# Scatter by batch without waits between experts, an experts' scan without GpSimd, and packed samples for the attention sums

## What was changed

In `attention_sums`, GpSimd copies a tile's samples to a contiguous buffer, and TensorE reads that. The keys and values have four buffers where they had two, and VectorE works on tile t-3 before t-5.

```diff
-                    nc.tensor.matmul(pxc[slot % 2][:], g["cen"][:], x[:, slot % 2, :, KS // 2::KS],
+                    nc.tensor.matmul(pxc[slot % 2][:], g["cen"][:], xp[:, slot % 2], start=True, stop=True
...
+        def _(pool):
+                    pool.wait_ge(x_in[slot % 2], turn * (8 * 16) + 16 * (slot // 2 + 1))
+                    wait(pool, centered, t - 1)
+                    nc.gpsimd.tensor_copy(xp[:, slot % 2].rearrange("p (r w) -> p r w", r=rows),
+                                          x[:, slot % 2, :, KS // 2::KS]).then_inc(packed, 1)
...
-                if at := locate(r, k, 5, tiles):      # kf, ahead of the biased kv of lag 3
...
-                    wait(dve, summed, t - 1)
+                    wait(dve, summed, t - 3)
...
+                if at := locate(r, k, 5, tiles):      # kf, now after it
```

```diff
+                    v.tensor_tensor(
+                        line(x3, slot).rearrange("p (j w i) -> p w j i", w=WINDOWS, i=WIN),
+                        rr[:, half, :, slot % SUP].rearrange("p w (i j) -> p w j i", j=ROWS),
+                        up[:, slot % 2].rearrange("p a (w v) o -> p w a (v o)", w=WINDOWS), ALU.add
...
+                    a(v25[:, slot % 2], vv[:, slot % 2], ACT.Copy, scale=0.25).then_inc(v25_ready, 1)
...
-                    mm(pvar[slot % 2][:], g["ones"][:], sq[:, slot % 2], start=True, stop=True).then_inc(var_ready, 1)
+                    for h, of in enumerate((slot - HALF, slot)):
+                        m = mm(pvar[slot % 2][64 * h:64 * h + 64, :], g["ones"][:, 0:64], sq[:, of % SUP],
+                               start=True, stop=True)
...
-                    v.tensor_tensor(lg[rows, slot // SUP, cols], pg[slot % 2][rows, :], rstd[rows, slot % 2], ALU.mult
+                    v.tensor_tensor(lg[:, slot // SUP, cols], pg[slot % 2][:], rstd[:, slot % 2], ALU.mult
...
-                    sp.dma_start(d["x3t"][bass.ds(st, 1)].rearrange("o (j p) c -> (o p) j c", p=128),
+                    sp.dma_start(d["x3t"][bass.ds(st, 1)].rearrange("o (p j) c -> (o p) (j c)", p=128),
```

```diff
+        SP_TO, POOL_TO = 22, 42
+        SP_FIRST, POOL_FIRST = 20, 44
+        def put_experts(eng, b, lo, hi, before, placed):
+            def expert(e, parity):
+                _, tokens = nc.values_load_multi_w_load_instructions(
+                    tokrow[0:1, bass.ds(e * BK + b * TOPK, TOPK)], (eng.engine,), ...)
+                for k in range(TOPK):
+                    eng.dma_start(xt[:, b, bass.ds(tokens[k], 1)], new[:, b, k, bass.ds(e, 1)],
+                                  allow_slow_non_contiguous=True).then_inc(placed[parity], 16)
...
+            with eng.Fori(lo // 2 + (not before), hi // 2) as pair:
+                for parity in range(2):
+                    eng.wait_ge(placed[parity], 16 * TOPK * (pair + (before // 2 - lo // 2)))
+                    expert(pair * 2 + parity, parity)
...
+            put_experts(sp, 0, 0, SP_FIRST, 0, put_by_sp)
+            put_experts(sp, LAST, 0, SP_TO, SP_FIRST, put_by_sp)
+            put_experts(sp, 0, SP_FIRST, EXPERTS, SP_FIRST + SP_TO, put_by_sp)
...
+            put_experts(act, 1, 0, EXPERTS, 0, put_by_act)
+            all_placed(act, put_by_pool, POOL_FIRST + POOL_TO - SP_TO)
+            put_experts(act, LAST, POOL_TO, EXPERTS, EXPERTS, put_by_act)
...
+            put_experts(pool, 2, 0, POOL_FIRST, 0, put_by_pool)
+            all_placed(pool, put_by_sp, SP_FIRST + SP_TO)
+            put_experts(pool, LAST, SP_TO, POOL_TO, POOL_FIRST, put_by_pool)
+            put_experts(pool, 2, POOL_FIRST, EXPERTS, POOL_FIRST + POOL_TO - SP_TO, put_by_pool)
```

More of the change, by code:

```diff
@@ L192, in attention_sums @@
             "kv_ready biased clipped exped mapped summed kept")
+        packed = s.sem("packed")
         x_in = s.sems("x_in0 x_in1")
@@ L200, in step @@
                     turn, slot, t = at
-                    wait(sp, centered, t - 1)
+                    wait(sp, packed, t - 1)
                     b, j = turn * 2 + slot // SUP, slot % SUP
@@ L282, in step @@
                                             ).then_inc(normed, 1)
+                if at := locate(r, k, 3, tiles):
+                    turn, slot, t = at
+                    wait(dve, summed, t - 3)
+                    for h in range(2):
+                        dve.wait_ge(kv_ready, 2 * t + 1 + h)
+                        for c in range(2):
+                            m = nc.vector.tensor_tensor(kv[:, slot % 4, 2 * h + c, 0:2 * C],
+                                                        pkv[h][:, c * 2 * C:(c + 1) * 2 * C], g["kvb"][:], ALU.add)
+                        m.then_inc(biased, 1)
+                    dve.wait_ge(biased, 2 * t + 2)
+                    wait(dve, exped, t - 1)
+                    nc.vector.tensor_scalar(km[:, slot % 2], kv[:, slot % 4, :, 0:C], 0.0, None, ALU.min
+                                            ).then_inc(clipped, 1)
                 if at := locate(r, k, 5, tiles):
@@ L286, in step @@
                     wait(dve, summed, t - 1)
-                    nc.vector.scalar_tensor_tensor(kf[:, slot % 2], kv[:, slot % 2, :, 0:C], 0.0, ke[:, slot % 2],
+                    nc.vector.scalar_tensor_tensor(kf[:, slot % 2], kv[:, slot % 4, :, 0:C], 0.0, ke[:, slot % 2],
                                                    ALU.max, ALU.add).then_inc(mapped, 1)
-                if at := locate(r, k, 3, tiles):
-                    turn, slot, t = at
-                    wait(dve, summed, t - 1)
[L292 to L301, removed]
                 at = locate(r, k, 6, tiles)
@@ L1252, in experts_scan @@
     n = PH
+    HALF = SUP // 2
     r_s = d["rs"].rearrange("w p c -> p w c")
@@ L1261, in experts_scan @@
         xt = s.sb("xt", [128, 2, SUP, 4, C])
-        sq, lnv, rstd = (s.sb(nm, [128, 2, TILE]) for nm in ("sq", "lnv", "rstd"))
+        sq = s.sb("sq", [128, SUP, TILE])
+        rstd = s.sb("rstd", [128, 2, TILE])
         lg = s.sb("lg", [128, 2, STOK // 2])
@@ L1283, in line, with pair_of, pair_at @@
             return buf[:, slot // SUP, (slot % SUP) * TILE:(slot % SUP + 1) * TILE]
+        def pair_of(turn, slot):
+            return (turn * 2 + slot // SUP) * HALF + slot % HALF
+        def pair_at(r, k, lag):
+            for j in range(HALF):
+                at = locate(r, k, lag + j, TILES)
+                if at and at[1] % SUP == HALF + j:
+                    turn, slot, _ = at
+                    return pair_of(turn, slot), slot, turn * 2 + slot // SUP
+            return None
         @block.sync
@@ L1334, in step @@
                     m.then_inc(turned, 1)
[L1335 to L1342, removed]
+                if found := pair_at(r, k, 5):
+                    pair, slot, st = found
+                    pe.wait_ge(squared, st * SUP + slot % SUP + 1)
+                    wait(pe, ln_ready, pair - 1)
+                    for h, of in enumerate((slot - HALF, slot)):
+                        m = mm(pvar[slot % 2][64 * h:64 * h + 64, :], g["ones"][:, 0:64], sq[:, of % SUP],
+                               start=True, stop=True)
+                    m.then_inc(var_ready, 1)
+                if found := pair_at(r, k, 6):
+                    pair, slot, st = found
+                    wait(pe, scaled, pair - 1)
+                    for h, of in enumerate((slot - HALF, slot)):
+                        m = mm(pg[slot % 2][64 * h:64 * h + 64, :], g["qcWcGc"][:, 2 * C:2 * C + EXPERTS],
+                               line(x3, of), start=True, stop=True)
+                    m.then_inc(gate_ready, 1)
+            run_steps(pe, TILES, 10, step)
         @block.scalar
@@ L1356, in step @@
                     a(y25[:, half], y2[:, half], ACT.Copy, scale=0.25).then_inc(y25_ready, 1)
-                if at := locate(r, k, 6, TILES):
+                if at := locate(r, k, 1, TILES):
                     turn, slot, t = at
-                    act.wait_ge(var_ready, t + 1)
-                    a(lnv[:, slot % 2], pvar[slot % 2][:], ACT.Ln, bias=g["eps"][:, 1:2]).then_inc(ln_ready, 1)
+                    act.wait_ge(v_ready, t + 1)
+                    wait(act, up_ready, t - 1)
+                    a(v25[:, slot % 2], vv[:, slot % 2], ACT.Copy, scale=0.25).then_inc(v25_ready, 1)
+                if found := pair_at(r, k, 6):
+                    pair, slot, st = found
+                    act.wait_ge(var_ready, pair + 1)
+                    wait(act, scaled, pair - 1)
+                    a(rstd[:, slot % 2], pvar[slot % 2][:], ACT.Ln, bias=g["eps"][:, 1:2]).then_inc(ln_ready, 1)
                 if at := locate(r, k, 4, TILES):
@@ L1363, in step @@
                     act.wait_ge(centered, t + 1)
[L1364 to L1370, removed]
+                    wait(act, var_ready, pair_of(turn, slot) - HALF + 1)
+                    a(sq[:, slot % SUP], pc[slot % 2][:], ACT.Square).then_inc(squared, 1)
+                if found := pair_at(r, k, 6):
+                    pair, slot, st = found
```

(84 more changed lines are left out.)

41 lines of the change are left out of this document (24 added, 17 removed).

## The program it belongs to

```python
# layer 0: sums over every fourth row and column of the normalised x
xs = ln_c(x)[:, :, 2::4, 2::4]
K, V = elu(k_w @ xs + k_b) + 1, v_w @ xs + v_b
KV, Ksum = einsum('nshd,nshv->nhdv', K, V / S), K.sum(axis=1)
...
# layer 1
x = x + resize_bilinear(y, 256 x 256) ...          # 2x upsampling, added
t = x as tokens (4, 65536, 128)
logits = ln_t(t) @ gate_w.T + gate_b               # 64 experts
probs = softmax(logits, axis=tokens)
topv, topi = top_k(probs, 8)                       # 8 tokens per expert and batch
pooled = sum_k topv * ln_t(t)[topi]
out = gelu(pooled @ weight1) @ weight2             # one vector per expert and batch
t[topi] += topv * out                              # 4 x 64 x 8 tokens, repeats add up
```

## Where the time went without the edit

| what | value |
|---|---|
| median of 3 runs | 9851.64 us (9835.8 to 9852.14) |
| profiled execution: own time, span | 9846.15 us, 9844.5 us |
| busy share of the span | PE 85%, DVE 71%, ACT 63%, POOL 45% |
| attention sums | end at about 329 us |
| experts' scan | about 7023 to 8831 us |
| scan, 8000 to 8300 us, busy | PE 290.53, DVE 277.46, POOL 219.60, ACT 220.44 us; DMA share 0.84; clock 1.00 |
| scatter, first put to last | 9203.8 to 9833.3 us |
| scatter, 9500 to 9700 us | POOL busy 96.76 us, DMA share 0.50, clock 0.50 |
| scatter, 9300 to 9800 us, SyncE's queue waiting for landings | 37.4 us (L1533) and 9.3 us (L1535) |

### One profiled run, no edit

One profiled execution on the slowest core, in us unless ns is written; L12 is line 12 of the kernel. 1 busy time (PEld: TensorE's weight loads), 2 busy tenths in 40 slices (PEclk: granted clock), 3 DMA queues, 4 the chain that ended last, 5 costly groups with the idle time before them and its releaser, 6 DMA issues. The chain is left out here.

```text
span 9844.5 us, 126260 instructions
## 1 busy us (share of the span) xinstructions
PE 8387.2 (85%) x29618; PEld 4862.4 (49%) x29618; DVE 7020.7 (71%) x12239; ACT 6195.9 (63%) x10583; POOL 4439.9 (45%) x3542
## 2 busy tenths in 40 slices
PE   6899999999999998898889698897899999985500
PEld 3455555555555554444444387787533333335400
DVE  2687788778878887898999666466698999982100
ACT  2698898888888887888888511111377777760000
POOL 0233333333333332777777432023377677751144
PEclk8999999999999999999999899999999999995555
DMA  3366666666666666566666401100488888873355
GB/s 123 84 121 111 119 111 119 111 119 111 120 111 119 111 119 171 242 275 267 252 260 275 175 10 61 70 34 37 146 251 235 248 252 249 243 223 107 39 2 2
DMA packets 1474717, 1436.34 MB, mean 146 GB/s; under 512 B 278370, under 2 KB 1394978, under 8 KB 1444962
## 3 DMA queue, kind: packets, MB, share of 16 engines
q1 hardware_dynamic: 1346466, 1431.67, 54.7%
q10 hardware_dynamic: 110592, 0.44, 1.5%
q0 software_dynamic: 17408, 1.35, 0.3%
HBM read 692.40 MB, written 740.32 MB: 146 GB/s over the span
## 5 line engine op out<-in xcount | busy, mean ns | idle before, releaser
L389 POOL TENSOR_TENSOR ap_x_low<-ap_x,ap_x_high 128x512 fp32r<-128x512 f32 x512 | 664.2, 1297 | 2084.9 <-DVE ap_x_high L82 2084.9
L1457 POOL TENSOR_TENSOR es_x<-es_rr,es_up 128x512 f32<-128x512 f32 x512 | 733.3, 1432 | 433.7 <-DVE es_up L1398 433.7
L82 DVE CAST ap_x_high<-ap_x 128x512 fp32r<-128x512 f32 x1024 | 763.4, 746 | 220.2 <-PE ap_pq L90 130.4
L90 PE MATMUL ap_pc<-ap_x_low,g_cen_high 128*128 128x512 f32 x1024 | 803.8, 785 | 79.6 <-POOL ap_x_low L401 78.0
L959 POOL TENSOR_TENSOR rn_xr<-rn_xr,rn_xn 128x512 f32<-128x512 f32 x512 | 649.4, 1272 | 419.7 <-DVE rn_xn L870 419.7
L401 POOL TENSOR_TENSOR ap_x_low<-ap_x,ap_x_high 128x512 fp32r<-128x512 f32 x512 | 660.2, 1290 | 337.7 <-DVE ap_x_high L82 337.7
L1466 POOL TENSOR_SCALAR es_v<-es_vv 128x260 f32<-128x260 f32 x512 | 579.4, 1132 | 221.3 <-DVE es_vv L1408 216.0
L753 PE MATMUL rn_pv<-rn_wy,g_VT 128*128 128x256 f32 x2160 | 549.6, 417 | 132.5 <-DVE rn_xn L870 115.3
L954 POOL TENSOR_TENSOR rn_xr<-rn_xr,rn_wy 128x2048 f32<-128x2048 f32 x128 | 580.6, 4574 | 97.5 <-ACT rn_wy L909 97.5
L1324 PE MATMUL es_pc<-es_x,g_cen 128*128 128x512 f32 x1024 | 577.8, 646 | 31.9 <-POOL es_x L1457 31.9
L1244 POOL TENSOR_TENSOR sg_yb<-sg_work 128x256 f32<-128x256 f32 (+1 forms) x136 | 142.7, 1049 | 992.4 <-DVE sg_work L1212 992.4
(11 more groups left out here) (234 smaller groups left out, 22455.5 us busy)
## 6 DMA issues: line engine op xcount, KB each, us to landing
rn_wy<-s_wxs SPq DMA_DIRECT2D x34, 4096.0 KB, 15.9
ap_x<-in_x SPq DMA_DIRECT2D x64, 2048.0 KB, 9.1
s_x1s<-ap_x SPq DMA_DIRECT2D x64, 2048.0 KB, 21.8
s_wxs<-ap_wx SPq DMA_DIRECT2D x64, 2048.0 KB
rn_xr<-s_x1s SPq DMA_DIRECT2D x32, 4096.0 KB, 12.2
s_rs<-rn_xr SPq DMA_DIRECT2D x32, 4096.0 KB, 11.3
es_rr<-s_rs SPq DMA_DIRECT2D x64, 2048.0 KB, 19.4
out_dram<-es_x SPq DMA_DIRECT2D x64, 2048.0 KB, 13.9
```

The costliest lines, as they stand in the source:

```text
L82: return eng.tensor_copy(out, x)
L90: m = nc.tensor.matmul(out, w, x, start=(i == 0), stop=(i == len(parts) - 1))
L389: nc.gpsimd.tensor_tensor(by_windows(x1_low, slot), tile_of(x1, slot), by_windows(x1_high, slot), ALU.subtract).then_inc(low1_ready, 1)
L1457: nc.gpsimd.tensor_tensor(line(x3, slot).rearrange("p (j w i) -> p j w i", w=WINDOWS, i=WIN), rr[:, half, :, slot % SUP].rearrange("p w (i ...
```

## Timing with the edit

The edit saved 1.3% of the run time.

| | before | changed |
|---|---|---|
| median | 9844.4 us (4 runs) | 9711.97 us (4 runs, 9708.72 to 9725.86) |
| ratio | | 0.9868, 95% interval 0.9851 to 0.9885 |
| profiled span | 9844.5 us | 9724.2 us |

A forecast was written before the change was run, and what follows sets the result against it. The prediction took put issuing to bound the scatter, TensorE the experts' scan with VectorE just under it, and VectorE to hold up TensorE in the attention sums; 9851 - 115 - 40 - 45 = 9650 us, range 9550 to 9760.

The forecast's parts named there:

- -115 us for the scatter: Scatter: with 672 to 688 puts on each of three queues it should end near 9720 us, saving 115 us.
- -40 for the scan: Experts' scan: VectorE takes GpSimd's add, saves half the scaling and stays just under TensorE; 40 us saved.
- -45 for the attention sums: Attention sums: new order shortens the ring, packed reading replaces strided, TensorE waits for kf; 45 us saved of about 300.
- the 0.93 on faster: Whole kernel: chance 0.93 that the change makes it faster, against 0.03 the same and 0.04 slower.
- The second step: Experts' scan: TensorE, busy 97% of the stretch, leaves at most some 3% to 5% of 1808 us to gain.
- VectorE's passes would shorten with GpSimd silent: Experts' scan: VectorE's 572 ns passes should shorten when GpSimd is silent, as their shortest were 403 ns.
- the 0.7 to 0.9 assumed: Experts' scan: the add that cost GpSimd 1431 ns takes perhaps 0.7 to 0.9 us on VectorE.
- the feared way to slower: Experts' scan: VectorE's add costs 1.43 us, so 4.4 us a tile against 3.5, 450 us more, 10140 us; slower 0.04.
- SyncE's 0.69 us a put: Scatter: SyncE's issuing cost from 453 us over 658 puts, 0.34 of it the transfer's own instruction.
- the assumed prices: Scatter: about 0.62 us a put on SyncE, needing 430 us, and about 0.72 on GpSimd, needing 480.
- read as room: Scatter: the transfer engines, half busy now, allow the scatter to save 115 us.
- The strided reading: Attention sums: strided reading costs 1103 against 909 ns a pass, 12 us over 64 passes.

## Review

### Why the prediction's total held and its terms did not

The forecast was 9650 us, 200 less than before, in a range of 9550 to 9760. Measured were 9711.97 us, 132 less than the 9844.4 before, a ratio of 0.9868 (0.9851 to 0.9885). The direction held. The terms were -115 us for the scatter, -40 for the scan and -45 for the attention sums, and the traces show +46, -100 and -60.5. That the total lies in the range is luck in good part: the scatter missed by 161 us to the bad side, and the other two by 75 us to the good side. With the other two as forecast and the scatter as measured the sum would have been 9812 us. And the 0.93 on faster was too sure, as 1.3% is less than the 2% from which a kernel counts as faster here.

**The main cause of the gain is the scan of the experts**, 1805.5 to 1705.5 us. The prediction allowed it 3 to 5% at most and said 40 us, since TensorE was 97% busy and its matmul columns stayed the same. Two steps of that failed. The columns stay, but two matmuls that write different 64-partition halves overlap, and TensorE's time for a tile without waits fell from 3.35 to 2.50 us. At 3.35 us the 512 tiles alone would be 1715 us, an estimate, so TensorE's cost had to fall as well for the scan to reach 1705.5. The overlap alone was worth little: with the pairs' matmuls made 128 columns wide, so that they don't overlap, a tile cost TensorE 3.0 us and the scan took 1719.6 us, against 1700.4 to 1713.7 in four runs with the overlap.

The second step: TensorE was not alone at the limit. With only GpSimd's add of the upsampled image put back into the changed kernel, the scan took 1804.9 us; VectorE was 90% busy and the transfer engines 75%. With only the old layout of the row scratch put back it took 1786.5 us; the transfer engines were 85% busy and VectorE 81%. Before the change they were at 84% and VectorE at 92%. So two further limits stood almost level before: VectorE held up by GpSimd, and the transfers. With the rest of the change in place, taking away the first alone gives 19 us, the second alone nothing, both together 100. Each of these is one execution, but 81 and 99 us are far outside the spread of the untouched scans. Not tried was the share of the pairing itself, which halves the scalings, logarithms and exponentials, nor that of moving the scaling by 0.25 to ScalarE.

That VectorE's passes would shorten with GpSimd silent was foreseen: the two passes a tile that build the upsampled image (`es_up`) took 420 ns in place of 572. But with GpSimd's add alone put back they stayed at 414 ns, and another pass paid, the vertical interpolation (`es_vv`), which starts together with the add: 1.40 us in place of 0.43. The Trainium skill, SBUF — State Buffer, "SBUF: two separate sides", says that a VectorE instruction with two SBUF inputs and a GpSimd instruction that reads SBUF exclude each other, and that whichever starts first holds their shared ports to its end. The trace agrees, as the 0.97 us lost is most of GpSimd's 1.27 us. The add itself cost VectorE 0.684 us, just below the 0.7 to 0.9 assumed, so the feared way to slower, at 1.43 us an add, did not come about. That the layout matters was missed altogether; the prediction said nothing of it.

**The scatter is the step that failed outright**, 629.5 to 675.6 us where 115 us were to be saved. The prediction took SyncE's 0.69 us a put as the cost of issuing alone, since its queue waited only 46.7 of 500 us, and let it fall to 0.62, and GpSimd's to 0.72. Measured were 0.745 and 0.95. GpSimd's term decides: 672 puts at 0.95 in place of 0.72 us are 155 of the 161 us by which the forecast missed. With the queues taking turns, each alone, the puts came every 0.652 and 0.788 us, near the assumed prices. Side by side a packet of 4 bytes on SyncE's queue takes 22.5 ns in place of 8.6, and a put of GpSimd lands after 5.6 us in place of 1.7. That the transfer engines were half busy was read as room, but the three queues were already in each other's way, at 19.6 ns a packet. Without the waits between experts the three together issued 3.54 puts a us, and with them 3.51. SyncE waited for landings 61.8 us of its 512 after the change, where it had been 46.7 of 500. The Trainium skill, DMA: Bandwidth & Descriptors, "Issuing engines are not separate DMA queues", says that transfers of all issuing engines run on the same 16 engines and interleave, and that several issuers only save the time to start a transfer. The traces agree: alone the three queues issue 1.53, 1.27 and 1.58 puts a us, 4.4 in sum, and together 3.5.

The loss against the kernel before comes from the division of the puts. GpSimd, the slowest, went from 512 to 672 puts; at 0.95 us that is 638 us, and ScalarE stood still for 133 us waiting for it, while SyncE ended 164 us before it. With GpSimd back at 512 puts, and batch 3 handed from SyncE straight to ScalarE, the scatter took 613.2 us. With the whole old scatter in the changed kernel it took 635.4. So the division costs 43 to 62 us, and the rest of the new scheme may be worth some 20 us, which one execution can't tell from the 19 us by which untouched scatters differ.

**The attention sums** were right in kind and gained 60.5 us against 45. TensorE's longest wait moved, as foreseen, from the normalised tile to the keys' feature map (`kf`) and came to 57.4 us. The strided reading was priced too low. The prediction compared a mean of 1103 ns with the 909 ns of the variance's passes over contiguous data, 12 us over 64 passes; but half of those 909-ns passes took 1033 ns or more, while the clock was at its lower level in part of the phase. At the full clock a contiguous pass takes 592 ns, and no strided one took less than 1077. The difference, 64 x 0.485 us, is about 31 us, an estimate of what packing gave. The sum also left out the clock. Before, TensorE stood idle 2.7 us ahead of a tile's first pass, and its granted clock was 0.85 on average from 160 to 200 us, between its two levels of 1.2 and 2.4 GHz, and the variance's passes took 909 ns. After, it stood idle 1.9 us for `kf`, the clock was 0.96, and the same passes took 678. What packing, order and clock gave each was not tried apart.

What stays open: whether GpSimd's descriptor memory adds to its pauses. With half as much again the scatter took 649.7 us, 7 us under the 656.4 to 675.6 of unchanged ones. Of GpSimd's pauses the profile puts only 1.2 us down to a landing that it waited for, so in what way the other queues slow it is not shown. The scan's limit after the change was not isolated either; VectorE's longest wait there, 161.8 of 1500 us, is for ScalarE's pass over the coarse image.

### What to carry to other kernels

A stage at 97% on one engine can have other limits at nearly the same height. Undo the parts of a change one at a time, and look for parts that each carry most of the gain, as that is the mark of two limits. Price a queue's transfers in the company that they will have: a rate taken from a stretch with three queues at work holds contention that removing semaphores doesn't remove. Count the joint rate first, here 3.5 puts a us, and divide the work so that all queues end together; a hand-over in the middle makes the others wait for the slowest. And compare a pass only with passes at the same clock.

### What the runs showed of the hardware

- Queues that write columns in packets of 4 bytes slow each other: on SyncE's queue 8.6 ns a packet alone and 22.5 with three at work; GpSimd's puts land after 1.7 us alone and 5.6 beside the others. Three queues together issued 3.5 puts a us, one alone 1.3 to 1.6.
- A VectorE pass over 260 elements took 430 ns with GpSimd silent and 1402 ns on average beside a GpSimd add of 1267 ns.
- Two fp32 matmuls with 64-wide weights and outputs on different 64-partition halves overlap: four passes of 512 columns took 1.01 us, and 1.72 us with 128-wide weights.
- A TensorE pass over 512 fp32 columns took 592 ns from a contiguous buffer and at least 1077 ns when it read every fourth element.
- TensorE's mean granted clock in the scan, 8000 to 8300 us, was 1.00 before, 0.91 after, and 1.00 with the 128-wide pairs.
